# Gated cross-attention block on one core: normalisation moved from GpSimd to VectorE and ScalarE, and a new order of the first loads

## The chip, the cores and the metric

The kernel runs on one core of a Trainium2 chip. The metric is the device time of one execution in microseconds (us). The engines are TensorE (PE; its weight loads are listed as PEld), VectorE (DVE), ScalarE (ACT), GpSimd (POOL) and SyncE (SP). All five run their own instruction stream in order and wait for each other by semaphores.

## The reference, cut to what matters

```python
x = x + tanh(g_xattn) * xattn(layernorm(x), ctx, ctx, w_q, w_k, w_v, w_out, mask)
x = x + tanh(g_ffn)   * ffn(layernorm(x), A_w, B_w, Wq_w, keys)

def xattn(q, k, v, ...):       # 32 heads of 16, in 8 key/value groups
    query, key, value = q @ w_q.T, k @ w_k.T, v @ w_v.T
    scores = where(mask, query.key / 4, min)
    return (softmax(scores) @ value) @ w_out.T

def ffn(x, ...):               # 64 experts of rank 8, the 16 best of a token are used
    gate = softmax over the 16 best of (x @ Wq_w.T) @ keys.T
    return ((x @ A_w.T) * gate) @ B_w.T * 2
```

x is 4 x 256 x 512, the context 4 x 64 x 512, all float32. layernorm is (x - mean) / sqrt(var + 1e-5) over the last axis, without weights.

## The kernel before, in words

A batch of 256 tokens is two tiles of 128 tokens, so there are eight tiles. Every product is a split product: each operand is divided into a rounded part (`_hi`) and what is left (`_lo`), and three matmuls take the place of one. On the way of one tile stand:

- The layer norm of a whole batch. DVE takes the sums (`tile_stats`, `batch_variance`, signal `var_ready`), POOL makes 1/sqrt(var + eps) as `rstd` and then writes the normalised tokens `xn` with one `tensor_scalar` per tile (`normalise`, line 307), and PE transposes them (`tokens_T`) for the query product (`queries`). `xn` and `rstd` have one buffer, so the next batch has to wait for the transposes of the one before.
- The scores (`scores`), one product against the keys spread out by head (`kb_hi`, `kb_lo`, which POOL builds for each batch in `keys`), and one that adds the mask through `q_mask`; the softmax on DVE and ACT; the transposed probabilities times the values (`attention`); the output product and the residual.
- The second layer norm, tile by tile: DVE sums (`stats_of_residual`), POOL's `rstd2`, DVE's `normalise2` (line 774, it writes the buffer named `wq`), PE's `tokens2_T`, and then router, expert columns, gate and expert output.

The order of the work on each engine is written out by hand. The parts that matter here:

- Start. PE runs 48 small matmuls on an identity (`WARM_UP`, line 1119), then the product of `wk` and `ctxT` (line 1123) that makes the keys of all batches, then the transposes of the first two tiles. ACT rounds the first two chunks of `wq`, copies the keys (`k_all_hi`), then the transposed tokens, and so on. DVE prepares `q_mask` from the mask (line 805) right after the variance of batch 0.
- POOL. After batch 0: small constants, the identities in `kb_lo`, the first keys (`first_keys`, line 323), `normalise(1)`, the split of `w_out` (lines 314 and 315, four chunks), the values of batch 0, three chunks of the expert weights `aw`, `keys(1)`, the fourth chunk, `normalise(2)`, `rstd2` of tile 0, the split of `bw`. The loads of `aw` and `bw` are issued by SP when the chunk before has been split (`w_split`).
- In the loop over tiles, POOL does `keys(b + 1)`, then `normalise(b + 2)`, and only then `rstd2` of the tile. So `normalise(3)` stands ahead of `rstd2` of tile 2.
- Loads. SP issues, in order, tile 0 of x, the mask twice, `wk`, `wq` chunks 0 and 2, four small ones, then x, `w_out` and the rest. ACT's queue issues tile 1 of x, `ctxT`, `wq` chunks 1 and 3, `wv`.

## Time and profile before

| | us |
|---|---|
| median of 3 runs | 203.02 (202.62 to 204.19) |
| profiled execution, device time | 203.64 |
| its span in the trace | 201.9 |
| busy in the span: PE / DVE / ACT / POOL | 172.1 / 156.4 / 94.8 / 85.1 |
| mean granted clock of PE | 0.941 |
| shares of the chain that ended last: PE / POOL / DVE / issue / ACT / DMA | 39% / 21% / 19% / 9% / 5% / 4% |

The span is the profiled time from the first to the last instruction; the device time of the same execution is 1.7 us longer. Busy times overlap, so they don't add up to the span. The chain is followed back from the last instruction, at each step to what released it. The granted clock is 1 where TensorE has its full 2.4 GHz and 0.5 where it has 1.2 GHz.

### The profile page before, as it was taken

What the parts mean: (1) busy time and instruction counts of PE and PEld (TensorE: products, weight loads), DVE (VectorE), ACT (ScalarE), POOL (GpSimd) and SP (SyncE); (2) the same over time, 40 slices, a digit from 0 to 9 for tenths busy, and PEclk for the clock granted to TensorE, in tenths of its full rate; (3) what the DMA queues carried; (4) which work ended last, traced back from release to release, by engine and by line L of the source; (5) the groups of instructions that cost most, each with busy time, mean ns of one, the idle gap of its engine ahead of it and who ended that gap; (6) DMA issues with size and microseconds to landing.
All of it is one profiled execution on the core that took longest, in us unless ns stands there. A gap on an engine that the chain in (4) does not pass through costs nothing.

```text
span 201.9 us, 3527 instructions
## 1 busy us (share of the span) xinstructions
PE 172.1 (85%) x1308; PEld 152.6 (76%) x1308; DVE 156.4 (77%) x344; ACT 94.8 (47%) x174; POOL 85.1 (42%) x128
## 2 busy tenths in 40 slices
PE   5399975979284999999649999999799989999893
PEld 5388965967284978999538988998597879769772
DVE  2439899977425999999949599998888999865962
ACT  2049947577031471785306545755374175620310
POOL 7884599998899911760460103820101010011000
PEclk9859997999758899999988999999999999999999
DMA  6995001332010000100001000100010010000002
GB/s 203 302 345 207 0 0 52 127 108 85 0 52 3 0 0 0 55 0 3 0 0 47 7 3 0 52 3 0 0 52 3 0 55 3 0 3 17 35 0 104
DMA packets 5088, 9.72 MB, mean 48 GB/s; under 512 B 960, under 2 KB 960, under 8 KB 4944
## 3 DMA queue, kind: packets, MB, share of 16 engines
q1 hardware_dynamic: 4352, 7.94, 11.0%
q10 hardware_dynamic: 720, 1.57, 2.6%
q8 instruction: 10, 0.16, 0.3%
q14 instruction: 6, 0.05, 0.1%
HBM read 7.41 MB, written 2.10 MB: 47 GB/s over the span
## 4 chain that ended last, share of the span: by engine, by line
PE 39%; POOL 21%; DVE 19%; issue 9%; ACT 5%; DMA 4%; SPq 1%; POOLq 0%; ACTq 0%
PE ps_m L230 6%; POOL xn L307 6%; PE ps_m L231 6%; PE ps_m L232 6%; PE ps_t L982 4%; PE ps_t L1042 4%; DMA wk<-in_wkT 4%; POOL aw_lo L315 3%; POOL wo_lo L315 3%; POOL rstd L297 3%; PE ps_s L230 2%; PE ps_s L232 2%; PE ps_s L231 2%; DVE probs L691 2%; POOL kb_lo L338 2%
## 5 line engine op out<-in xcount | busy, mean ns | idle before, releaser
L433 ACT ACTIVATE probs<-probs 128x512 f32<-128x512 f32 x32 | 20.3, 634 | 34.3 <-DVE probs L691 34.2
L296 POOL TENSOR_SCALAR veps<-mv 128x1 f32<-128x1 f32 (+1 forms) x12 | 2.8, 236 | 66.4 <-DVE mv L768 54.5
L1024 PE MATMUL ps_s<-kb_hi,q_both 128*128 128x256 f32 x64 | 20.4, 340 | 8.7 <-DVE probs L691 4.4
L681 DVE TENSOR_REDUCE smax<-ps_s 128x8 f32<-128x512 f32 x32 | 21.7, 677 | 3.0 <-PE ps_s L1025 2.8
L691 DVE TENSOR_TENSOR probs<-ps_s,smax 128x512 f32<-128x512 f32 x32 | 22.0, 686 | 0.7
L1024 PEld LDWEIGHTS ps_s<-kb_hi,q_both 128*128 128x128 f32 x64 | 14.0, 218 | 10.5 <-issue 5.3
L701 DVE TENSOR_REDUCE den<-probs 128x8 f32<-128x512 f32 x32 | 20.5, 677 | 0.9 <-ACT wk L446 0.9
L1025 PE MATMUL ps_s<-kb_lo,q_mask 128*128 128x256 f32 x64 | 18.4, 309 | 0.0
L230 PE MATMUL ps_m<-aw_hi,x2T_hi 128*128 128x288 f32 x56 | 17.5, 313 | 0.8 <-DVE x2T_lo L640 0.8
L307 POOL TENSOR_SCALAR xn<-x,mv,rstd 128x512 f32<-128x512 f32 x8 | 17.0, 2132 | 0.4
L232 PE MATMUL ps_m<-aw_hi,x2T_lo 128*128 128x288 f32 x56 | 16.7, 297 | 0.0
L231 PE MATMUL ps_m<-aw_lo,x2T_hi 128*128 128x288 f32 x56 | 16.6, 297 | 0.0
L1042 PE MATMUL ps_t<-ident,probs 128*128 128x128 f32 x100 | 15.2, 286 | 0.5 <-ACT probs L433 0.4
L982 PE MATMUL ps_t<-ident,wq 128*128 128x128 f32 x52 | 9.0, 301 | 7.4 <-DVE wq L774 6.8
L439 ACT COPY pT<-ps_t 128x512 f32<-128x512 f32 x14 | 8.1, 586 | 13.2 <-PE ps_t L1042 13.1
L1025 PEld LDWEIGHTS ps_s<-kb_lo,q_mask 128*128 128x128 f32 x64 | 14.0, 219 | 0.1
L1042 PEld LDWEIGHTS ps_t<-ident,probs 128*128 128x128 f32 x100 | 12.2, 147 | 1.8 <-ACT probs L433 0.6
L982 PEld LDWEIGHTS ps_t<-ident,wq 128*128 128x128 f32 x52 | 6.3, 151 | 9.2 <-DVE wq L774 7.9
L338 POOL TENSOR_SCALAR kb_lo<-k_lo,head_of_four 64x256 fp32r<-64x256 f32 x24 | 11.5, 481 | 2.2
L774 DVE TENSOR_SCALAR wq<-x,mv,rstd 128x512 f32<-128x512 f32 x8 | 4.8, 595 | 9.8 <-POOL rstd L297 9.8
L347 POOL TENSOR_SCALAR vb<-wv,half 128x128 f32<-128x128 f32 x8 | 3.1, 394 | 21.4 <-PE ps_m L1057 20.9
L230 PEld LDWEIGHTS ps_m<-aw_hi,x2T_hi 128*128 128x128 f32 x56 | 10.8, 192 | 1.1 <-issue 1.0
(174 smaller groups left out, 534.7 us busy)
## 6 DMA issues: line engine op xcount, KB each, us to landing
out_x<-x SPq DMA_DIRECT2D x8, 256.0 KB, 2.0
x<-in_x SPq DMA_DIRECT2D x3, 512.0 KB, 11.8
w_raw<-in_woT SPq DMA_DIRECT2D x1, 1024.0 KB, 11.2
w_raw<-in_aT SPq DMA_DIRECT2D x4, 256.0 KB, 3.2
w_raw<-in_bT SPq DMA_DIRECT2D x4, 256.0 KB, 3.1
ctxT<-in_ctxT ACTq DMA_DIRECT2D x1, 512.0 KB, 4.6
wq<-in_wqT ACTq DMA_DIRECT2D x2, 256.0 KB, 6.8
wq<-in_wqT SPq DMA_DIRECT2D x2, 256.0 KB, 8.1
```

The costliest lines, as they stand in the source:

```text
L230: pe.matmul(to, lhs_hi, rhs_hi, start=first, stop=False)
L231: pe.matmul(to, lhs_hi, rhs_lo, start=False, stop=False)
L232: return pe.matmul(to, lhs_lo, rhs_hi, start=False, stop=last)
L307: pool.tensor_scalar(xn[:, t, :], x[:, TB * b + t, :], mv[:, t, 0:1], rstd[:, t:t + 1], ALU.subtract, ALU.mult).then_inc(xn_ready, 1)
L433: act.activation(view, view, ACT.Exp).then_inc(exp_done, 1)
L681: dve.reduce_max(smax[:, j, :], score_bank[j][:].rearrange("p (h s) -> p h s", s=CT), AX.X) \
L691: dve.tensor_tensor(bank_probs(t, j).rearrange("p g (h s) -> p g h s", s=CT), score_bank[j][:].rearrange("p (g h s) -> p g h s", g=2, s=CT ...
L701: ins = dve.reduce_sum(den[:, 2 * (j // 2):2 * (j // 2) + 2, (j % 2) * HG:(j % 2 + 1) * HG], bank_probs(t, j).rearrange("p g (h s) -> p g ...
L982: last = pe.transpose(bank[:, P * c:P * (c + 1)], src[:, P * c:P * (c + 1)], ident[:])
L1024: pe.matmul(to, q_both[:, c, g2, cols], kh, start=True, stop=False)
L1025: last = pe.matmul(to, q_mask[:, c, g2, cols], kl, start=False, stop=True)
L1042: last = pe.transpose(pT_bank[t][c][:, P * i:P * (i + 1)], probs[:, t % 2, p // 2, P * (p % 2):P * (p % 2 + 1)], ident[:])
```

## The change

- Tiles 0 and 1 (batch 0) are normalised by DVE, in a `tensor_scalar` per tile that has the form of `normalise2`. The step stands where the `q_mask` step stood; `q_mask` is made later, behind DVE's part of the first keys and ahead of `queries(0, 0)`.
- The tiles of batches 1 to 3 are normalised by ACT, as `x * rstd + shift`, with rstd and shift read from one column per tile. POOL makes shift = -(mean * rstd) in two operations on 128 x 2 numbers (`rstd_batch`). ACT does batch 1 ahead of `exps(0, 0)`, batch 2 behind `probs_T(1, 3)` in tile 0's stage, batch 3 behind `queries_beside_mask` in tile 2's stage. DVE's `batch_variance` now waits for `rstd_ready` in place of `xn_ready`.
- `ctxT` and `wk` are loaded in halves. SP and ACT each issue one half of both right behind their tile of x. The mask goes behind the `wq` chunks on SP. PE's first product waits for each half apart.
- `WARM_UP` is 60 in place of 48.

```diff
--- before.py
+++ after.py
@@ -55,7 +55,7 @@
     SCALE = DH ** -0.5
     SCALING = 32 / 16
     BIG = 3.3895313892515355e38
-    WARM_UP = 48
+    WARM_UP = 60
     TAKEN = -3.0e38
     KB = 3 * HG
 
...
@@ -239,11 +240,12 @@
             xv = x_in.rearrange("b (t p) d -> p (b t) d", p=P)
             ov = out.rearrange("b (t p) d -> p (b t) d", p=P)
             sp.dma_start(x[:, 0:1, :], xv[:, 0:1, :]).then_inc(x_first_s[0], 16)
+            sp.dma_start(ctxT[:, 0:2, :, :], ctxT_in[:, 0:2, :, :]).then_inc(ctx_in_s[0], 16)
+            sp.dma_start(wk[:, 0:2, :], wkT_in[:, 0:2, :]).then_inc(wk_in_s[0], 16)
+            for c in (0, 2):
+                sp.dma_start(wq[:, c, :], wqT_in[:, c, :]).then_inc(wq_in_s[c], 16)
             for h in range(2):
                 sp.dma_start(maskT[CT * h:CT * (h + 1), :], maskT_in).then_inc(mask_in_s, 16)
-            sp.dma_start(wk[:, :, :], wkT_in).then_inc(wk_in_s, 16)
-            for c in (0, 2):
-                sp.dma_start(wq[:, c, :], wqT_in[:, c, :]).then_inc(wq_in_s[c], 16)
             sp.dma_start(wr[:, :], wr_in).then_inc(small_in_s, 16)
             sp.dma_start(keysT[:, :], keysT_in).then_inc(small_in_s, 16)
             sp.dma_start(gates[:, 0:1], g_attn_in.partition_broadcast(P)).then_inc(small_in_s, 16)
...
@@ -296,16 +298,17 @@
                 then(pool.tensor_scalar(veps_, var, EPS, 0.0, ALU.add, ALU.add))
                 return pool.tensor_tensor(out_, veps_, neg_half[:, 0:veps_.shape[1]], ALU.pow)
 
-            def normalise(b):
+            def rstd_batch(b):
                 pool.wait_ge(var_ready, b + 1)
                 if b:
                     pool.wait_ge(xn_ready, TB * b)
-                then(inv_sqrt(rstd[:], veps[:], mv[:, :, 1]))
-                for t in range(TB):
-                    if b:
-                        pool.wait_ge(xT_ready, TB * (b - 1) + t + 1)
-                    pool.tensor_scalar(xn[:, t, :], x[:, TB * b + t, :], mv[:, t, 0:1], rstd[:, t:t + 1],
-                                       ALU.subtract, ALU.mult).then_inc(xn_ready, 1)
+                ins = inv_sqrt(rstd[:], veps[:], mv[:, :, 1])
+                if b == 0:
+                    signal(ins, rstd_ready, 1)
+                    return
+                then(ins)
+                then(pool.tensor_tensor(shift[:], mv[:, :, 0], rstd[:], ALU.mult))
+                signal(pool.tensor_scalar(shift[:], shift[:], -1.0, 0.0, ALU.mult, ALU.add), rstd_ready, b + 1)
 
             def split_weight(hi, lo, loaded, n, of=range(DC)):
 
...
@@ -347,7 +350,7 @@
                     signal(pool.tensor_scalar(vb[:, :, h, :], v[:, b, :, :], half[:, h:h + 1], 0.0,
                                               ALU.mult, ALU.add), vb_done, 2 * b + h + 1)
 
-            normalise(0)
+            rstd_batch(0)
 
             then(pool.memset(half[:], 1.0))
             then(pool.affine_select(out=half[:], in_=half[:], compare_op=ALU.is_ge, fill=0.0,
...
@@ -369,7 +372,7 @@
                 signal(pool.tensor_scalar(kb_lo[rows, :, g2, :, :], ident[rows, rows].unsqueeze(1).unsqueeze(1)
                                           .to_broadcast([CT, DC, HG, CT]), 1.0, 0.0, ALU.mult, ALU.add), key_idents, g2 + 1)
             first_keys()
-            normalise(1)
+            rstd_batch(1)
             split_weight(wo_hi, wo_lo, [wo_in_s] * DC, 0)
             pool.wait_ge(v_done, 4)
             values(0)
...
@@ -383,7 +386,7 @@
                 if s % TB == 1 and b + 1 < B:
                     values(b + 1)
                 if s % TB == 0 and b + 2 < B:
-                    normalise(b + 2)
+                    rstd_batch(b + 2)
                 pool.wait_ge(var2_ready, s + 1)
                 signal(inv_sqrt(rstd2[:], veps2[:], mv2[:, 1:2]), rstd2_ready, s + 1)
                 if s == 0:
...
@@ -394,7 +397,8 @@
         def _(act):
             xv = x_in.rearrange("b (t p) d -> p (b t) d", p=P)
             act.dma_start(x[:, 1:2, :], xv[:, 1:2, :]).then_inc(x_first_s[1], 16)
-            act.dma_start(ctxT[:, :, :, :], ctxT_in).then_inc(ctx_in_s, 16)
+            act.dma_start(ctxT[:, 2:4, :, :], ctxT_in[:, 2:4, :, :]).then_inc(ctx_in_s[1], 16)
+            act.dma_start(wk[:, 2:4, :], wkT_in[:, 2:4, :]).then_inc(wk_in_s[1], 16)
             for c in (1, 3):
                 act.dma_start(wq[:, c, :], wqT_in[:, c, :]).then_inc(wq_in_s[c], 16)
             act.dma_start(wv[:, :, :], wvT_in).then_inc(wv_in_s, 16)
...
@@ -405,6 +409,14 @@
 
             def flat(a):
                 return a.rearrange("p c n -> p (c n)")
+
+            def normalise(b):
+
+                act.wait_ge(rstd_ready, b + 1)
+                act.wait_ge(xT_ready, TB * b)
+                for t in range(TB):
+                    act.activation(xn[:, t, :], x[:, TB * b + t, :], ACT.Identity, scale=rstd[:, t:t + 1],
+                                   bias=shift[:, t:t + 1]).then_inc(xn_ready, 1)
 
             def tokens_T(b, t):
 
...
@@ -513,6 +525,7 @@
             act.activation(tanh_g[:], gates[:], ACT.Tanh).then_inc(tanh_ready, 1)
             act.wait_ge(m_ready, 1)
             copy_hi(aw_hi[:, :, D:D + E], ps_m[2][:, 0:DC * E].rearrange("p (c e) -> p c e", c=DC), m_hi_done)
+            normalise(1)
             exps(0, 0)
             exps(0, 1)
             tokens_T(1, 0)
...
@@ -574,12 +587,15 @@
                     exps(2, 1)
                     probs_T(1, 2)
                     probs_T(1, 3)
+                    normalise(2)
                     denominators(1)
                     exps(2, 2)
                 elif s % TB == 0:
                     queries(b + 1, 1)
                     gated_T(s - 1)
                     queries_beside_mask(b + 1, 1)
+                    if b + 2 < B:
+                        normalise(b + 2)
                     exps(s + 2, 0)
                     exps(s + 2, 1)
                     tokens2_T(s)
...
@@ -654,7 +670,7 @@
             def batch_variance(b):
 
                 if b:
-                    dve.wait_ge(xn_ready, TB * b)
+                    dve.wait_ge(rstd_ready, b)
                 dve.wait_ge(dve_step, stats_step[0])
                 for t in range(TB):
                     ins = dve.bn_aggr(mv[:, t, :], stats[:, t, :])
...
@@ -799,11 +815,10 @@
             for t in range(TB):
                 tile_stats(0, t)
             batch_variance(0)
-            dve.wait_ge(mask_in_s, 32)
-            for g2 in range(2):
-                rows = slice(CT * (1 - g2), CT * (2 - g2))
-                dve.tensor_scalar(q_mask[rows, :, g2, :], maskT[rows, :].unsqueeze(1).to_broadcast([CT, DC, S]),
-                                  1.0, BIG, ALU.subtract, ALU.mult).then_inc(mask_ready, 1)
+            dve.wait_ge(rstd_ready, 1)
+            for t in range(TB):
+                dve.tensor_scalar(xn[:, t, :], x[:, t, :], mv[:, t, 0:1], rstd[:, t:t + 1],
+                                  ALU.subtract, ALU.mult).then_inc(xn_ready, 1)
             split_wq(0)
             dve.wait_ge(k_all_done, 1)
             low(k_all_lo[:], ps_s[0][:, 0:B * CT], k_all_hi[:]).then_inc(k_all_lo_done, 1)
...
@@ -820,6 +835,11 @@
             for hh in range(HG):
                 dve.tensor_scalar(kb_lo[CT:P, :, 1, hh, :], k_lo[CT:P, :, 0, :].bitcast(f32), head_of_four[CT:P, hh:hh + 1],
                                   0.0, ALU.mult, ALU.add).then_inc(kb_lo_first[1], 1)
+            dve.wait_ge(mask_in_s, 32)
+            for g2 in range(2):
+                rows = slice(CT * (1 - g2), CT * (2 - g2))
+                dve.tensor_scalar(q_mask[rows, :, g2, :], maskT[rows, :].unsqueeze(1).to_broadcast([CT, DC, S]),
+                                  1.0, BIG, ALU.subtract, ALU.mult).then_inc(mask_ready, 1)
             queries(0, 0)
             for t in range(TB):
                 tile_stats(1, t)
...
@@ -1117,9 +1137,10 @@
             pe.wait_ge(consts, 1)
             for i in range(WARM_UP):
                 last = pe.matmul(ps_s[2][:, 0:P], ident_bf[:], ident_bf[:], start=True, stop=True)
-            pe.wait_ge(ctx_in_s, 16)
-            pe.wait_ge(wk_in_s, 16)
             for c in range(DC):
+                if c % 2 == 0:
+                    pe.wait_ge(ctx_in_s[c // 2], 16)
+                    pe.wait_ge(wk_in_s[c // 2], 16)
                 last = pe.matmul(ps_s[0][:, 0:B * CT], wk[:, c, :], ctxT[:, c, :, :].rearrange("p b s -> p (b s)"),
                                  start=c == 0, stop=c == DC - 1)
             last.then_inc(k_all_ready, 1)
```

On DVE at the start, in the kernel before, from the first sums (`stats`) to the second batch's variance:

```order
L650 BN_STATS stats<-x 128x6 x2
L660 BN_AGGR mv<-stats 128x2 x2
L805 TENSOR_SCALAR q_mask<-maskT 64x4x256 x2
L640 TENSOR_TENSOR wq_lo<-wq,wq_hi 128x512
L640 TENSOR_TENSOR k_all_lo<-ps_s,k_all_hi 128x256
L640 TENSOR_TENSOR xT_lo<-ps_t,xT_hi 128x4x128 x2
L640 TENSOR_TENSOR wq_lo<-wq,wq_hi 128x512 x3
L816 CAST k_hi<-ps_m 128x512 x2
L821 TENSOR_SCALAR kb_lo<-k_lo,head_of_four 64x4x64 x4
L640 TENSOR_TENSOR q_both<-ps_m,q_both 64x2x256 x2
L650 BN_STATS stats<-x 128x6 x2
L660 BN_AGGR mv<-stats 128x2 x2
```

The same place on DVE in the changed kernel:

```order
L666 BN_STATS stats<-x 128x6 x2
L676 BN_AGGR mv<-stats 128x2 x2
L820 TENSOR_SCALAR xn<-x,mv,rstd 128x512 x2
L656 TENSOR_TENSOR wq_lo<-wq,wq_hi 128x512
L656 TENSOR_TENSOR k_all_lo<-ps_s,k_all_hi 128x256
L656 TENSOR_TENSOR xT_lo<-ps_t,xT_hi 128x4x128 x2
L656 TENSOR_TENSOR wq_lo<-wq,wq_hi 128x512 x3
L831 CAST k_hi<-ps_m 128x512 x2
L836 TENSOR_SCALAR kb_lo<-k_lo,head_of_four 64x4x64 x4
L841 TENSOR_SCALAR q_mask<-maskT 64x4x256 x2
L656 TENSOR_TENSOR q_both<-ps_m,q_both 64x2x256 x2
L666 BN_STATS stats<-x 128x6 x2
```

The two `xn` steps are new, and `q_mask` has moved from the third row to the tenth, ahead of the query parts and the second batch's sums.

On POOL in the kernel before, around the normalisation of batch 1 (`kb_hi` are the first keys, `wo` is `w_out`):

```order
L323 TENSOR_SCALAR kb_hi<-k_hi,head_of_four 128x4x64 x8
L296 TENSOR_SCALAR veps<-mv 128x2
L297 TENSOR_TENSOR rstd<-veps,neg_half 128x2
L307 TENSOR_SCALAR xn<-x,mv,rstd 128x512 x2
L314 TENSOR_SCALAR wo_hi<-w_raw 128x512
```

and in the changed kernel:

```order
L326 TENSOR_SCALAR kb_hi<-k_hi,head_of_four 128x4x64 x8
L298 TENSOR_SCALAR veps<-mv 128x2
L299 TENSOR_TENSOR rstd<-veps,neg_half 128x2
L310 TENSOR_TENSOR shift<-mv,rstd 128x2
L311 TENSOR_SCALAR shift<-shift 128x2
L317 TENSOR_SCALAR wo_hi<-w_raw 128x512
```

Two 128 x 512 steps went and two 128 x 2 steps came. The same holds at the two later places, behind the fourth `aw` chunk and behind `keys(2)`.

## Rows read from the trace of the kernel before

**Rows 1.** The chain of waits in order of time: start us, us, what.

```profile
2.43 7.36 DMA wk<-in_wkT
9.92 3.75 PE ps_s L1123 x8
...
25.12 0.24 POOL veps L296
...
26.29 4.15 POOL xn L307 x2
30.52 0.62 POOL wo_hi L314
...
57.48 4.15 POOL xn L307 x2
61.92 0.59 POOL rstd L297
62.54 0.97 DVE wq L774
...
99.49 4.15 POOL xn L307 x2
...
104.53 0.56 DVE wq L774
```

**Rows 2.** DMA issues: out<-in, queue, count, KB each, us from issue to landing.

```profile
ctxT<-in_ctxT ACTq DMA_DIRECT2D x1, 512.0 KB, 4.6
...
wq<-in_wqT SPq DMA_DIRECT2D x2, 256.0 KB, 8.1
...
maskT<-in_maskT SPq DMA_DIRECT2D x2, 16.0 KB, 5.7
```

**Rows 3.** Windows: us, then busy us of PE, PEld, DVE, ACT, POOL, PE's clock, DMA share, GB/s.

```profile
5.50:6.00 0.50, 0.50 (x11) 0.50 (x10) 0.02 (x1) 0.00 (x0) 0.24 (x1) 1.00 0.91 140
...
6.60:9.00 2.40, 0.01 (x1) 0.00 (x0) 0.61 (x1) 0.00 (x0) 2.29 (x3) 1.00 0.95 333
9.00:13.50 4.50, 3.58 (x9) 2.75 (x10) 2.32 (x3) 1.14 (x2) 3.93 (x10) 0.50 0.96 346
...
65.30:101.50 36.20, 34.09 (x281) 30.92 (x280) 35.10 (x80) 19.55 (x35) 16.31 (x25) 0.98 0.02 8
...
104.60:108.00 3.40, 2.87 (x9) 2.48 (x10) 3.37 (x6) 1.79 (x3) 0.00 (x0) 0.50 0.00 0
```

**Rows 4.** Timeline: start us, us, engine, line, op, out<-in, count, [idle before <-releaser].

```profile
6.01 0.73 POOL L297 TENSOR_TENSOR rstd<-veps,neg_half 128x2 f32<-128x2 f32 x1
...
8.39 2.27 DVE L805 TENSOR_SCALAR q_mask<-maskT 64x1024 fp32r<-64x1024 uint8 x2 [2.87 <-DMA maskT<-in_maskT]
...
21.91 1.39 DVE L640 TENSOR_TENSOR q_both<-ps_m,q_both 64x512 fp32r<-64x512 f32 x2 [0.77 <-ACT q_both L404]
...
23.33 1.29 DVE L650 BATCH_NORM_STATS2 stats<-x 128x6 f32<-128x512 f32 x2
...
65.28 0.69 DVE L640 TENSOR_TENSOR x2T_lo<-ps_t,x2T_hi 128x512 fp32r<-128x512 f32 x1 [0.47 <-ACT x2T_hi L404]
...
100.78 0.18 DVE L768 BATCH_NORM_AGGREGATE mv<-stats 128x2 f32<-128x6 f32 x1
...
101.93 0.40 PE L232 MATMUL ps_m<-bw_hi,zgT_lo 128*128 128x512 f32 x1
...
106.90 0.63 PE L232 MATMUL ps_m<-bw_hi,zgT_lo 128*128 128x512 f32 x1
```

**Rows 5.** Waits from 0 to 70 us: who waited for whom, us, times, longest.

```profile
DVE wq L774 <- POOL rstd L297: 5.5, 1, 5.5
...
DVE smax L681 <- PE ps_s L1025: 2.8, 1, 2.8
```

**Rows 6.** Costliest groups: line, engine, op, out<-in, count | busy, mean ns | idle before.

```profile
L433 ACT ACTIVATE probs<-probs 128x512 f32<-128x512 f32 x32 | 20.3, 634 | 34.3 <-DVE probs L691 34.2
L296 POOL TENSOR_SCALAR veps<-mv 128x1 f32<-128x1 f32 (+1 forms) x12 | 2.8, 236 | 66.4 <-DVE mv L768 54.5
```

More of the change, by code:

```diff
@@ L94, in gated_cross_attention_kernel @@
         half = sb("half", [P, 2])
+        shift = sb("shift", [P, TB])
         neg_half = sb("neg_half", [P, TB])
@@ L194, in gated_cross_attention_kernel @@
         aw_in_s, bw_in_s = ([sem(f"{n}_loaded{c}") for c in range(DC)] for n in ("aw", "bw"))
-        ctx_in_s, wk_in_s, wv_in_s, mask_in_s, small_in_s = (
-            sem(n) for n in ("ctx_loaded", "wk_loaded", "wv_loaded", "mask_loaded", "small_loaded"))
+        ctx_in_s, wk_in_s = ([sem(f"{n}_loaded{h}") for h in range(2)] for n in ("ctx", "wk"))
+        wv_in_s, mask_in_s, small_in_s = (sem(n) for n in ("wv_loaded", "mask_loaded", "small_loaded"))
         pool_step = sem("pool_step")
@@ L210, in gated_cross_attention_kernel @@
         dve_step = sem("dve_step")
-        var_ready = sem("var_ready")
+        var_ready, rstd_ready = sem("var_ready"), sem("rstd_ready")
         xn_ready, xT_ready, xT_hi_done, xT_lo_done = (sem(n) for n in ("xn_ready", "xT_ready", "xT_hi_done", "xT_lo_done"))
```

## The prediction, made before the changed kernel had run

> **What bounds the kernel now.** I read the chain of waits first, in order of time [rows 1]. It has three parts. From 2.4 to 15 us it is a load and TensorE: `wk` lands at 9.8 us, and the keys' product takes 3.75 us behind it. From 25.1 to 62.5 us the chain is POOL without a break: it goes from the variance of batch 1 through two normalisations and all weight splits to the `rstd` that DVE's second norm of tile 0 waits for. After that it runs over DVE and PE, with one more piece of POOL at 99.5 us. Three rows of `xn` of 4.15 us lie on it; the fourth, batch 0's, is hidden behind `wk`.
>
> Second, the windows [rows 3]. PE is idle from 6.6 us, its granted clock is still 1.00 until 9.0, then 0.50, so the keys' product runs at 1.2 GHz. From 65.3 to 101.5 us DVE is busy 35.1 of 36.2 us: there nothing but DVE's own start time matters. Third, the waits [rows 5]: before 70 us DVE waits 5.5 us for POOL's `rstd` and 2.8 us for scores that themselves wait for POOL's keys. This is the room that a shorter POOL chain can use, 8.3 us.
>
> **Part by part.** *The loads.* `wk` lands 7.4 us after its issue [rows 1], while `ctxT`, twice its size, takes 4.6 us [rows 2]. On SP `wk` stands behind two mask loads, 16 KB each, that take 5.7 us to land, and from 5.5 to 6.0 us all engines together move 140 GB/s where later they move 333 to 346 [rows 2, 3]. In the change, x (512 KB), `ctxT` (512) and `wk` (256) are first on both queues, 1,280 KB. `ctxT` was in at 5.8 us, with 1,040 KB issued up to it; the other 240 KB at 333 GB/s are 0.7 us: about 6.6 us. Bounds: 5.8 us (as `ctxT` now) and 9.8 us (as `wk` now). I take 6.6, since no mask row stands in the way.
>
> *Warm-up.* 12 more matmuls; 11 fit in 0.5 us late in the warm-up [rows 3], so 0.55 us, and PE is done at 7.2 us. The warm-up, not the load, then sets the start, and there is no idle gap in which the clock falls. The product takes half of 3.75, 1.9 us, at the full clock, and ends at 9.1 instead of 13.7 us; at 0.50 it would end at 11.0.
>
> *First tiles.* `rstd` is there at 6.75 us [rows 4]. DVE's two `xn` at 0.56 to 0.97 each (the two durations of the same form, [rows 1]) end between 7.9 and 8.7 us, ahead of 9.1: no cost. The SBUF page of the Trainium skill ("SBUF — State Buffer", on the two sides of the memory) says that DVE and GpSimd lock a shared port pair against each other for whole instructions. The row of 0.97, taken as POOL began a split, fits that, against 0.56 beside an idle POOL; here the longer one is hidden as well. The `wq` chunks now take 8.1 us from issue; their place in the sum of bytes moves up, and I expect the first two at 7.7 us, in time for ACT's roundings ahead of the key copy at 9.1. So transposes, their copies and the query products come 4.6 us earlier by the product, and 0.5 us more since the eight transposes (1.7 us now) run at the full clock: 5.1 us.
>
> *`q_mask` moved.* It costs DVE 2.27 us [rows 4], now free. In its new place DVE is ready at 21.91 - 0.77 = 21.14 before, so 16.0 now; the mask steps end at 18.3, and the query parts, which started at 21.91 [rows 4], start at 18.3: earlier by 3.6, not 5.1. They and the sums of batch 1 (1.29 us) set POOL's start. Mask, `wk`, x and `w_out` are in long before. **Term 1: 3.6 us.**
>
> *POOL's `xn`.* From `veps` to the first split took 30.52 - 25.12 = 5.40 us [rows 1]. Now: `veps` and `rstd` with gaps 1.17 (26.29 - 25.12), and two 128x2 steps. Their nearest row is `veps` itself, 0.24 us and 0.08 of gap each; `rstd`, 0.73, is the upper bound. So 1.8 us (up to 2.8): 3.6 us less (down to 2.6). The same at 57.5 us. **Term 2: 7.1 us** (5.2 to 7.6). The cover for POOL's new pace: loads of `aw` and `bw` are issued by POOL's own splits and move with them; the scores of tile 1 and the values that it must wait for come 3.6 us earlier too, where POOL comes 7.2 earlier, and `values(0)` was begun at once, so at most some tenths are lost. DVE's 8.3 us of waits hold 7.1 us, with 1.2 left. What is late next is DVE itself.
>
> *ACT's `xn`.* Six of them. The nearest row is the exponential, 0.63 us for 128x512 [rows 6]. The page "ScalarE: Activation LUTs" of the Trainium skill (on what a table load and an ACTIVATE cost) says that each operand read from a column adds 93 ns, so an estimate by it is 0.8 us. ACT waits 34 us in all for DVE in front of its exponentials [rows 6]. Batch 1's pair lies in such a gap, batch 2's in front of `denominators(1)`, where ACT had 1.2 us idle. In tile 2's stage ACT must wait for `shift` (about 100 us in the old time) and comes to `exps(4, 0)` 1.3 us late, which PE wants only 8 us later. No cost.
>
> *Clock around 63 us.* With PE idle less, the transposes and the copy that DVE waited 0.47 us for [rows 4] are there in time. **Term 3: 0.5 us.** From there DVE is solid to 101.5.
>
> *Tile 2's stage.* The variance of its second norm is ready at 100.96 us [rows 4], but POOL is in `xn` until 103.6, and DVE's norm starts at 104.53 [rows 1]. POOL needs 62.54 - 61.92 + 0.32 = 0.94 us for `veps` and `rstd`, with hops 1.1: the norm starts at 102.05. **Term 4: 2.5 us.** The gap in PE behind 102.3 us shrinks with it, from 2.8 to some tenths, and the stretch of 0.50 clock at 104.6 us [rows 3] should go. Six 512-column matmuls at 0.63 a record overlap to 0.43 each, at the full clock to 0.23 (0.63 against 0.40 a record, [rows 4]), 1.0 us over those that were slow, and 0.3 for the transposes. DVE waits for PE there soon after. **Term 5: 1.3 us** (0 if the clock falls all the same).
>
> Sum: 3.6 + 7.1 + 0.5 + 2.5 + 1.3 = 15.0 us. The profiled execution would go from 203.64 to 188.6 (span 186.9); it lies 0.6 above the median, so the median goes from 203.02 to **188.0 us**.
>
> **Rivals.** *A: the start gains nothing.* `wk` comes late in halves too, say at 9.8 us, the upper bound. PE then cools as before, the product ends at 13.7, and `q_mask` in its new place makes DVE 1.5 us late (21.14 + 2.27 against 21.91). Terms 2 to 5 stay: 203.0 + 1.5 - 11.4 = 193.1 us. For it: the bytes ahead of `wk` are hardly fewer. The Trainium skill says in "DMA: Bandwidth & Descriptors" (issuing engine by pattern, queues and rings) that SP's and ACT's queues run on the same 16 engines in turns, so that spreading a load over both saves issue time only. By that rule halves as such bring nothing, and only the mask's new place and the order count. Against it: `ctxT`'s 4.6 us and the dip to 140 GB/s. Between A and the forecast lies a product on time at 1.2 GHz, some 190 us. Chance of A and this middle: 0.22.
>
> *B: a new bound in the middle.* POOL comes 11 us earlier, but DVE has 1.2 us of slack only, and an ACT pair in the wrong place (1.3 to 1.6 us each, three pairs) or a fall of the clock in a new gap eats part: two such losses give 191 to 192 us. Chance 0.15.
>
> *C: more comes.* Fewer gaps keep the clock up past 113 us, and the start gives its full 5.1 us if POOL's chain is not held by `q_mask`: 185 to 186 us. Chance 0.10.
>
> *D: slower than before, by TensorE's clock.* The stretches at 0.50 lie behind PE's idle gaps. The new waits, ACT's `xn` in front of the transposes of batches 1 and 3, could make gaps that bring such stretches into the part behind 65 us. A us at 0.50 costs about 0.45 us (1.3 us of the 3.4 where DVE shares the bound, up to a half where PE is alone). It would turn the sign from 15.0 / 0.45 = 33 us of additional low clock on, and 205.5 us is reached with 39. Against it: the same PE work in less time leaves fewer gaps. Chance 0.03.
>
> **Chances and range.** Forecast (186 to 190) 0.50, A with its middle 0.22, B 0.15, C 0.10, D 0.03. The range 184.8 to 193.5 takes in the forecast with the bounds of terms 1, 2 and 5, B, most of C and most of A. Two runs of this kernel that differ by under 1% can't be told apart. Faster by over 1%: 0.94; within 1%: 0.03; slower: 0.03.
>
> **What would show it.** In the profile of the changed kernel: the keys' product starts at about 7.2 us, right behind the warm-up, with clock 1.00 (A: it waits for `wk` or `ctxT`). The variance of batch 1 at 21.4 and the first `wo` split at about 23.2 us (Term 1, 2). DVE's first second norm near 51.8 us in place of 62.5; POOL no longer its last releaser by more than about 1 us. In tile 2's stage DVE waits under 0.6 us for `rstd` and no stretch of 0.50 follows. ACT's `xn` take 0.6 to 0.8 us and nobody waits for them long. I am wrong if DVE shows new idle time between 40 and 52 us, or if the transposes of the first tiles wait for `wq` by way of ACT.

## The result, and the profile after

The changed kernel takes **190.39 us** (median of 4 runs, 190.03 to 191.18) where the kernel before takes 203.31 (4 runs beside it): a ratio of 0.937 with a 95% interval of 0.932 to 0.942. The forecast was 188.0 with a range of 184.8 to 193.5. The profiled execution, 191.18 us with a span of 189.5, is the slowest of the four. Two later series of the same kernel, on two other occasions, gave 189.06 and 189.20.

First the page of the kernel after: busy times, the slices of POOL and of TensorE's clock, and the chain by engine.

```profile
PE 167.4 (88%) x1320; PEld 147.3 (78%) x1320; DVE 156.5 (83%) x346; ACT 98.9 (52%) x180; POOL 69.7 (37%) x126
...
POOL 7637489988889207801301048201010100101000
PEclk9999998589999999999999999999999999999999
...
PE 47%; DVE 35%; ACT 5%; DMA 5%; issue 4%; POOL 2%; ACTq 1%; POOLq 0%; DVEq 0%
```

POOL's share of the chain fell from 21% to 2%, DVE's rose from 19% to 35%. DVE's busy time is what it was; POOL lost 15.4 us, which is eight `xn` of some 2 us less the `shift` steps.

Where the chain begins now is in its first pieces (start us, us, what):

```profile
2.19 8.85 DMA wq<-in_wqT
...
11.06 0.62 ACT wq_hi L408
...
12.48 1.29 DVE xT_lo L656 x2
13.77 1.80 DVE wq_lo L656 x3
...
18.17 0.81 DVE q_mask L841
```

The keys' product, which followed `wk` in one piece of 3.75 us [rows 1], now comes in two. From the timeline of PE (start us, us, engine, line, op, out<-in, count, [idle before <-releaser]):

```profile
7.01 1.10 PE L1144 MATMUL ps_s<-ctxT,wk 128*128 128x256 f32 x4
9.84 1.10 PE L1144 MATMUL ps_s<-ctxT,wk 128*128 128x256 f32 x4 [1.73 <-DMA wk<-in_wkT]
10.78 1.04 PE L1002 MATMUL ps_t<-ident,xn 128*128 128x128 f32 x8
```

and the loads behind it, from the DMA issues (KB, us from issue to landing):

```profile
wq<-in_wqT SPq DMA_DIRECT2D x2, 256.0 KB, 8.3
wq<-in_wqT ACTq DMA_DIRECT2D x2, 256.0 KB, 9.1
...
wk<-in_wkT SPq DMA_DIRECT2D x1, 128.0 KB, 5.2
wk<-in_wkT ACTq DMA_DIRECT2D x1, 128.0 KB, 8.0
```

The first half started on time and at the full clock. ACT's half of `wk` landed 2.8 us after SP's, and ACT's first chunk of `wq`, the second of the four, only at 11.04 us.

POOL at batch 1 and at the first second norm, from its timeline:

```profile
23.10 0.23 POOL L298 TENSOR_SCALAR veps<-mv 128x2 f32<-128x2 f32 x1 [2.32 <-issue]
23.41 0.72 POOL L299 TENSOR_TENSOR rstd<-veps,neg_half 128x2 f32<-128x2 f32 x1
24.21 0.20 POOL L310 TENSOR_TENSOR shift<-mv,rstd 128x2 f32<-128x2 f32 x1
24.50 0.19 POOL L311 TENSOR_SCALAR shift<-shift 128x2 f32<-128x2 f32 x1
24.77 0.62 POOL L317 TENSOR_SCALAR wo_hi<-w_raw 128x512 fp32r<-128x512 f32 x1
...
52.87 0.23 POOL L298 TENSOR_SCALAR veps<-mv 128x1 f32<-128x1 f32 x1 [0.17 <-DVE mv L784]
```

From `veps` to the first split it is 1.67 us where it was 5.40 [rows 1]. At 52.87 us POOL waits for DVE, by 0.17 us. DVE's own rows there:

```profile
41.66 1.39 DVE L656 TENSOR_TENSOR q_both<-ps_m,q_both 64x512 fp32r<-64x512 f32 x2 [3.34 <-ACT q_both L408]
...
53.93 0.80 DVE L790 TENSOR_SCALAR wq<-x,mv,rstd 128x512 f32<-128x512 f32 x1
...
92.96 0.55 DVE L790 TENSOR_SCALAR wq<-x,mv,rstd 128x512 f32<-128x512 f32 x1 [0.48 <-POOL rstd L299]
```

The wait of 5.5 us for `rstd` at tile 0 [rows 5] is gone, and that of tile 2 is 0.48 where it was 2.99. In its place stands a wait of 3.34 us for the second batch of queries. PE's granted clock was 0.50 from 32.2 to 39.0 us, while it made them.

### The profile page after: what moved, and what is told of

It is laid out like the page before. It is cut to its first block, busy times and chain, and to the rows that moved or that the text cites. A ratio compares the mean times of both kernels' runs of the same rounds, so it can differ in the third digit from the quotient of the medians.

```text
span 189.5 us, 3563 instructions
## 1 busy us (share of the span) xinstructions
PE 167.4 (88%) x1320; PEld 147.3 (78%) x1320; DVE 156.5 (83%) x346; ACT 98.9 (52%) x180; POOL 69.7 (37%) x126
## 4 chain that ended last, share of the span: by engine, by line
PE 47%; DVE 35%; ACT 5%; DMA 5%; issue 4%; POOL 2%; ACTq 1%; POOLq 0%; DVEq 0%
PE ps_m L231 7%; PE ps_m L232 7%; PE ps_m L233 7%; DMA wq<-in_wqT 5%; PE ps_t L1062 5%; DVE probs L707 4%; DVE q_both L656 4%; DVE smax L697 4%; PE ps_t L1002 4%; PE ps_m L1077 3%; PE ps_s L231 3%; PE ps_s L233 2%; PE ps_s L232 2%; DVE x L776 2%; DVE stats L783 2%
## 5 line engine op out<-in xcount | busy, mean ns | idle before, releaser
L1044 PE MATMUL ps_s<-kb_hi,q_both 128*128 128x256 f32 x64 | 18.2, 312 | 6.0 <-DVE probs L707 6.0
L1044 PEld LDWEIGHTS ps_s<-kb_hi,q_both 128*128 128x128 f32 x64 | 12.3, 192 | 7.7 <-DVE probs L707 7.1
L1045 PE MATMUL ps_s<-kb_lo,q_mask 128*128 128x256 f32 x64 | 16.6, 287 | 0.0
L1062 PEld LDWEIGHTS ps_t<-ident,probs 128*128 128x128 f32 x100 | 11.7, 144 | 3.7 <-ACT probs L445 1.2
L1045 PEld LDWEIGHTS ps_s<-kb_lo,q_mask 128*128 128x128 f32 x64 | 12.4, 194 | 0.1
L231 PE MATMUL ps_m<-xT_hi,wq_hi 128*128 128x256 f32 x32 | 10.6, 330 | 0.0
L232 PEld LDWEIGHTS ps_m<-aw_lo,x2T_hi 128*128 128x128 f32 x56 | 10.6, 188 | 0.0
L233 PEld LDWEIGHTS ps_m<-aw_hi,x2T_lo 128*128 128x128 f32 x56 | 10.5, 188 | 0.0
L439 ACT CAST q_mask<-q_both 64x512 fp32r<-64x512 f32 x16 | 9.9, 618 | 0.3
```

What stands on the lines that cost most here:

```text
L231: pe.matmul(to, lhs_hi, rhs_hi, start=first, stop=False)
L232: pe.matmul(to, lhs_hi, rhs_lo, start=False, stop=False)
L233: return pe.matmul(to, lhs_lo, rhs_hi, start=False, stop=last)
L439: act.copy(q_mask[rows, 2 * j:2 * j + 2, g2, :], q_both[rows, 2 * j:2 * j + 2, g2, :]).then_inc(q_mask_done, 1)
L1044: pe.matmul(to, q_both[:, c, g2, cols], kh, start=True, stop=False)
L1045: last = pe.matmul(to, q_mask[:, c, g2, cols], kl, start=False, stop=True)
```

## The experiments

**The theory** I started from: the gain is POOL's `xn` of batches 1 to 3 (terms 2 to 5, 11.4 us) plus a start that is worth 3.6 us only if the loads, PE and DVE's `xn` are all early. **Its rivals**: the loads give nothing (what they bring is hidden), or they give their 3.6 us by themselves; and for the 2.4 us that the first measurement lies above the forecast, a cause in the change (halves, the mask, the warm-up) against one that comes and goes. Ratios are to the kernel before, run beside each series (203.48, 202.84 and 203.41 us).

### The two parts, one at a time

**again**: the changed kernel, unedited. 

> The changed kernel once more, to see which of its rows come again. Theory 1 (one lagging share of a load): the ACT half of wk landed at 9.7 us, 2.8 us after SP's half, because one of its 16 shares came late, and that lag changes from execution to execution; then the keys' product starts at 7.0 us again, and its second half starts somewhere between 7.6 and 9.8 us. Rival (order of the queue): it is late each time, 9.5 to 10 us. Theory 2 (clock): the stretch at 0.50 from 32.2 to 39.0 us is not there each time; without it DVE's first second norm comes about 1 us earlier than 53.9 us and the run is some 0.8 us shorter. The time: 190.4 us, within 0.5.

Measured: 189.06 us, ratio 0.931 (0.928 to 0.935), span 187.2.

```profile
6.75 1.95 PE L1144 MATMUL ps_s<-ctxT,wk 128*128 128x256 f32 x8
...
23.22 0.62 POOL L317 TENSOR_SCALAR wo_hi<-w_raw 128x512 fp32r<-128x512 f32 x1
...
38.01 1.39 DVE L656 TENSOR_TENSOR q_both<-ps_m,q_both 64x512 fp32r<-64x512 f32 x2 [1.20 <-ACT q_both L408]
...
51.32 0.95 DVE L790 TENSOR_SCALAR wq<-x,mv,rstd 128x512 f32<-128x512 f32 x1 [0.95 <-POOL rstd L299]
```

Here the product runs in one piece, and the first split starts at the 23.2 us of the forecast. What was late in the first profile comes and goes with the execution. That this is all of the 1.3 us between the two series isn't shown, and 189.06 lies below the 190.4 within 0.5 that was expected: the three runs of the first series that have no trace took 190.03 to 190.43 us at a mean clock of 0.99 to 1.00, and the six here took 188.84 to 190.05.

**norm_only**: the three changes of `xn` alone. The loads, their order, 48 warm-up matmuls and the place of the `q_mask` step (now behind DVE's `xn`) are those of before.

```diff
-            sp.dma_start(ctxT[:, 0:2, :, :], ctxT_in[:, 0:2, :, :]).then_inc(ctx_in_s[0], 16)
-            sp.dma_start(wk[:, 0:2, :], wkT_in[:, 0:2, :]).then_inc(wk_in_s[0], 16)
...
             for h in range(2):
                 sp.dma_start(maskT[CT * h:CT * (h + 1), :], maskT_in).then_inc(mask_in_s, 16)
+            sp.dma_start(wk[:, :, :], wkT_in).then_inc(wk_in_s[0], 16)
```

> The changed kernel with the loads, their waits, the 48 warm-up matmuls and the place of q_mask as in the kernel before (q_mask right behind DVE's two xn). Theory (POOL's chain): the move of xn carries nearly all of the gain. The start stays (variance of batch 1 at 25.0 us), POOL's first wo step comes at 26.8 instead of 30.5 us, the second norm of tile 0 at 55.2 to 55.5 instead of 62.5, that of tile 2 at 94.5 to 95.0, time 191.5 to 193 us. Rival (the loads carry half): 196 to 198 us.

Measured: 192.14 us, 0.946 (0.941 to 0.951). `wk` lands as late as before, and PE waits for it:

```profile
8.53 1.41 DVE L823 TENSOR_SCALAR q_mask<-maskT 64x1024 fp32r<-64x1024 uint8 x2 [0.69 <-DMA maskT<-in_maskT]
...
10.14 2.80 PE L1142 MATMUL ps_s<-ctxT,wk 128*128 128x256 f32 x8 [2.75 <-DMA wk<-in_wkT]
```

So this version is 11.3 us faster than the kernel before, and the new loads, with 60 matmuls and the new place of `q_mask`, bring 3.1 more. The 11.3 isn't all of terms 2 to 5 (11.4 forecast): in this profile POOL starts batch 1 at 24.39 us, 0.73 earlier than before, since the product took 2.80 us and not 3.75. The granted clock fell at 11.1 us in this execution and at 9.0 in that of before. From there to the end the profile gains 10.9.

**loads_only**: the new loads, 60 matmuls and the new place of `q_mask`; all `xn` on POOL.

```diff
-            rstd_batch(0)
+            normalise(0)
...
-            rstd_batch(1)
+            normalise(1)
```

> The kernel before with the new loads, the 60 warm-up matmuls and the new place of q_mask, but all xn on POOL. Theory (POOL's chain): POOL's two xn of batch 0 end at about 11.3 us, so the transposes start there; the variance of batch 1 at about 23.3 us in place of 25.0, everything behind it 1.5 to 2 us earlier up to 62 us, the stall of tile 2's stage as before: 201 to 202 us. Rival (the loads carry half): 196 to 198 us. A third reading, that q_mask in its new place eats the start's gain without the moved xn: 203 us, no change.

Measured: 202.86 us, 0.997 (0.994 to 1.001): next to nothing. Its timeline shows why.

```profile
7.08 4.15 POOL L308 TENSOR_SCALAR xn<-x,mv,rstd 128x512 f32<-128x512 f32 x2
11.28 0.66 PE L984 MATMUL ps_t<-ident,xn 128*128 128x128 f32 x4 [1.31 <-POOL xn L308]
13.06 2.49 POOL L370 TENSOR_SCALAR kb_lo<-ident 64x1024 fp32r<-64x1024 f32 x2
13.20 3.49 DVE L642 TENSOR_TENSOR wq_lo<-wq,wq_hi 128x512 fp32r<-128x512 f32 x3
...
24.32 0.25 DVE L662 BATCH_NORM_AGGREGATE mv<-stats 128x2 f32<-128x6 f32 x2
```

The product was done at 9.5 us, but the second tile's transposes waited for POOL's `xn` until 11.3. And POOL's constants, pushed behind, then met DVE's three `wq_lo`: 3.49 us, where the timeline of the changed kernel has 1.89 (1.80 of it on the chain above). Batch 1's variance came at 24.57 us, 0.4 earlier than before. The time is the "no change" of the third reading, not the 201 to 202 us of the theory.

**pool0**: the changed kernel, with batch 0's two `xn` on POOL again.

```diff
                 if b == 0:
                     signal(ins, rstd_ready, 1)
+                    for t in range(TB):
+                        pool.tensor_scalar(xn[:, t, :], x[:, t, :], mv[:, t, 0:1], rstd[:, t:t + 1],
+                                           ALU.subtract, ALU.mult).then_inc(xn_ready, 1)
                     return
```

> The changed kernel with one thing undone: the first two tiles (batch 0) are normalised by POOL again, 1.8 us each by the rows of before, and DVE goes on to tiles 2 and 3's sums. Theory A (the first tiles stand at the head of the chain: DVE's xn is worth what the product and the tokens wait): the first transposes of tokens come 2 to 3 us later, q_mask is made beside POOL's steps (2.27 us again), var(1) comes 1.5 to 3 us later, 190.5 to 192 us. Theory B (what counts is POOL freed of batches 1 and 2 alone, the start being hidden behind the operands' landing): within 0.5 us of the changed kernel, 189.0 to 189.7 us.

Measured: 191.93 us, 0.945 (0.941 to 0.949), as theory A had it. The same two prices stand in its timeline:

```profile
11.20 0.70 PE L1000 MATMUL ps_t<-ident,xn 128*128 128x128 f32 x4 [1.34 <-POOL xn L308]
...
13.16 3.45 DVE L658 TENSOR_TENSOR wq_lo<-wq,wq_hi 128x512 fp32r<-128x512 f32 x3
...
19.06 1.77 DVE L839 TENSOR_SCALAR q_mask<-maskT 64x1024 fp32r<-64x1024 uint8 x2
```

They add up: DVE's second `xT_lo` ends 1.0 us later than in the first repeat and `wq_lo` takes 1.6 longer, and DVE comes to `q_mask` 2.5 us later. One thing in it was wrong: `q_mask` takes 1.77 us, not 2.27. It stands beside POOL's first keys here, and stood beside `xn` before.

Together: no part 1, loads alone 0.997, `xn` alone 0.946, everything but batch 0's `xn` on DVE 0.945, everything 0.931. Early loads and DVE's `xn` of batch 0 bring 3 us together; the loads bring at most 0.6 without it (the interval takes in nothing). What DVE's `xn` brings without the loads was not run apart. The trace of the kernel before suggests nothing: POOL's two `xn` ended at 11.4 us there, ahead of the product at 13.7. That is the theory; both rivals on the loads fall.

### What of the loads matters

**warm48**: `WARM_UP = 48` in place of 60. 

> The changed kernel with 48 warm-up matmuls. Theory: the product is bound by the loads (second half from 9.75 us), so the 12 matmuls, which end at 6.9 us, only fill a gap; without them PE is idle from about 6.3 us to 6.9 and the clock stays at 1.00: time as with 60, within 0.3 us. Rival (the clock hangs on them): the clock falls to 0.50 before the transposes, as in the kernel before, and the run is 1 to 2 us longer.

Measured: 189.24 us, 0.931 (0.928 to 0.935): the count is worth nothing that can be measured. The product starts at 6.72 us, right behind the 48th matmul.

**again2**: the changed kernel, unedited, beside the next three. 

> The changed kernel once more, beside the next three. Time 189 to 190.5 us; the keys' product starts at 6.7 to 7.0 us, its second half at once or, with a lagging share, up to 3 us later.

Measured: 189.20 us, 0.933 (0.929 to 0.937). ACT's half of `wk` was late here too (7.3 us to landing, so 9.0 us), and the variance of batch 1 came 0.9 us later than in the first repeat. But the product started only at 8.21 us, not at the 6.7 to 7.0 expected: the 60 warm-up matmuls took 6.28 us here, and 4.84 and 4.83 in the two profiles above. By an estimate from these rows either of the two alone would have put its end at 10.1 to 10.2 us.

**whole**: `ctxT` in one load on ACT's queue, `wk` in one on SP's, everything else as changed.

```diff
-            sp.dma_start(ctxT[:, 0:2, :, :], ctxT_in[:, 0:2, :, :]).then_inc(ctx_in_s[0], 16)
-            sp.dma_start(wk[:, 0:2, :], wkT_in[:, 0:2, :]).then_inc(wk_in_s[0], 16)
+            sp.dma_start(wk[:, :, :], wkT_in).then_inc(wk_in_s[0], 16)
...
-            act.dma_start(ctxT[:, 2:4, :, :], ctxT_in[:, 2:4, :, :]).then_inc(ctx_in_s[1], 16)
-            act.dma_start(wk[:, 2:4, :], wkT_in[:, 2:4, :]).then_inc(wk_in_s[1], 16)
+            act.dma_start(ctxT[:, :, :, :], ctxT_in).then_inc(ctx_in_s[0], 16)
```

> The changed kernel with ctxT whole on ACT's queue and wk whole on SP's, so nothing is halved, but wk still stands behind x alone, with the mask behind the wq chunks. Theory (what stood ahead of wk on its queue): wk lands by 6.5 us and ctxT, 768 KB deep on its queue, by 6 to 7 us; the product starts at about 7 us and the time is that of the changed kernel within 0.5 us. Rival (the halves do it): one of the two is in at 8 us or later, the time is 1 to 2.5 us longer.

Measured: 188.61 us, 0.930 (0.926 to 0.934), and in the last series **whole2**, the same kernel. 

> The kernel with the keys' operands as one load on each queue once more, as the neighbour on this chip of the next three. Expected 188.3 to 189.3 us, as in its first run (188.61).

 It took 188.81, 0.929 (0.926 to 0.933). The halves bring nothing. Whole loads are perhaps 0.5 us better; the intervals overlap.

The profile of whole2 shows what the warm-up can do to the start:

```profile
2.09 6.28 PE L1137 MATMUL ps_s<-ident_bf 128*128 128x128 bf16 x60 [2.09 <-POOL ident_bf L288]
8.21 1.95 PE L1142 MATMUL ps_s<-ctxT,wk 128*128 128x256 f32 x8
```

Both operands were in at 6.6 us (`ctxT`, issued at 1.2, took 5.4), and the product stood behind the warm-up until 8.21. In the single records of a trace the small matmuls start 107 ns apart at first and 56 ns apart later. The step from one to the other came 2.8 us behind the first matmul where 60 of them took 4.8 us and 5.8 us behind it here. The trace has no clock record ahead of that step, so the 1.00 that the windows print there isn't a reading. It cost little here, since ACT's second rounding of `wq` waited for its chunk until 9.38 us, and the copy of the keys behind it came at 10.19. A warm-up of 48 with whole loads was not run.

**mask_early**: the two mask loads right behind tile 0 of x on SP, and the `q_mask` step right behind DVE's `xn`.

```diff
             sp.dma_start(x[:, 0:1, :], xv[:, 0:1, :]).then_inc(x_first_s[0], 16)
+            for h in range(2):
+                sp.dma_start(maskT[CT * h:CT * (h + 1), :], maskT_in).then_inc(mask_in_s, 16)
             sp.dma_start(ctxT[:, 0:2, :, :], ctxT_in[:, 0:2, :, :]).then_inc(ctx_in_s[0], 16)
```

> The changed kernel with the two mask loads back in second place on SP and q_mask right behind DVE's two xn, where DVE waits for the first wq chunk. Theory (Term 1's loss is q_mask's place): the mask's bytes cost the loads little, q_mask falls into DVE's idle time from 7.7 us, and the query parts, then the variance of batch 1, come 1.0 to 1.3 us earlier than in the changed kernel (not 1.8, since ACT's part of the queries is then awaited); 0.5 to 1 us shorter. Rival (the mask ahead of wk made it late): wk's SP half lands 1.5 to 3 us later and the product with it; 1 to 2 us longer.

Measured: 192.93 us, 0.950 (0.945 to 0.955), 3.7 us above the changed kernel beside it: the rival, at twice its price. Its loads:

```profile
ctxT<-in_ctxT ACTq DMA_DIRECT2D x1, 256.0 KB, 3.7
ctxT<-in_ctxT SPq DMA_DIRECT2D x1, 256.0 KB, 7.3
wk<-in_wkT ACTq DMA_DIRECT2D x1, 128.0 KB, 4.9
wk<-in_wkT SPq DMA_DIRECT2D x1, 128.0 KB, 7.7
maskT<-in_maskT SPq DMA_DIRECT2D x2, 16.0 KB, 4.8
```

and what PE made of it:

```profile
10.89 2.04 PE L1144 MATMUL ps_s<-ctxT,wk 128*128 128x256 f32 x4 [2.83 <-DMA wk<-in_wkT]
```

32 KB of mask in front cost SP's halves of `ctxT` and `wk` 3.6 and 2.8 us from issue to landing against ACT's. They were also issued 1.2 and 1.4 us later than in again2, since SP spends 1.16 us on issuing the two mask loads, so SP's half of `wk` landed at 10.8 us and not at 6.3. So of the new order it is the mask's place that counts. The dip of the transfer rate that the prediction took as the mask's is another matter. It stands in the windows of the changed kernel as well, where no packet of the mask starts before 8.3 us (us, busy us of the engines, clock, DMA share, GB/s):

```profile
5.50:6.00 0.50, 0.50 (x13) 0.50 (x11) 0.00 (x0) 0.00 (x0) 0.35 (x2) 1.00 1.01 137
6.00:6.50 0.50, 0.50 (x13) 0.50 (x11) 0.00 (x0) 0.00 (x0) 0.50 (x1) 1.00 0.73 178
```

### What bounds the middle now

**stats_first**: the sums and the variance of batch 1 ahead of `q_mask` and the query parts on DVE.

```diff
+            for t in range(TB):
+                tile_stats(1, t)
+            batch_variance(1)
             dve.wait_ge(mask_in_s, 32)
```

> The changed kernel with the sums and the variance of batch 1 ahead of q_mask and the query parts on DVE. Theory (POOL's chain is still the bound up to tile 0's second norm, with 0.95 us of slack): POOL starts its rstd when the first keys are done, 2 us earlier; the second norm of tile 0 comes 0.7 to 1.0 us earlier, then DVE itself is the bound: 0.7 to 1 us shorter. Rival (DVE is the bound there already): no change, within 0.3 us.

Measured: 190.29 us, 0.939 (0.934 to 0.944), no gain on the 189.20 beside it where 0.7 to 1 was expected. The variance came 3.6 us earlier (18.46 us for 22.09) and the first split 2.7 us earlier, but POOL then waited (engine, line, for whom: us, times, longest):

```profile
POOL vb L350 <- ACT wv L539: 2.1, 1, 2.1
```

and the second norm of tile 0 started at 51.60 us (52.28 in the neighbour). POOL's next supplier, the values that ACT copies, is as tight as its first. Why the time is longer while this row is earlier stays open: six runs spread from 188.99 to 191.53, and the profile is of the fastest of them (span 187.3), while that of its neighbour again2 is of the slowest of its six (189.66).

**mask_pool**: `q_mask` made by POOL ahead of its first keys, on top of the whole loads.

```diff
+            pool.wait_ge(mask_in_s, 32)
+            for g2 in range(2):
+                rows = slice(CT * (1 - g2), CT * (2 - g2))
+                signal(pool.tensor_scalar(q_mask[rows, :, g2, :], maskT[rows, :].unsqueeze(1).to_broadcast([CT, DC, S]),
+                                          1.0, BIG, ALU.subtract, ALU.mult), mask_ready, g2 + 1)
             first_keys()
```

> q_mask is made by POOL, in front of its first_keys, instead of by DVE ahead of the query parts; the keys' operands as one load on each queue. Theory A (DVE is what the first query batch waits for, since it stands for the mask and then makes q_mask for 1.4 to 1.8 us): DVE's first q_both starts when ACT's does, its query parts and so the sums of batch 1 end about 1.5 us sooner, var(1) and the norm2 of tile 0 come 1 us sooner or more, 187.3 to 187.9 us. Theory B (POOL sets the middle: its first_keys and then its weights are what norm2 follows from): first_keys starts later by the step's time on POOL (1 to 2 us), rstd_batch(1) follows it instead of var(1), and the gain is eaten: 188.3 to 189.5 us.

Measured: 191.51 us, 0.942 (0.939 to 0.946): theory B's mechanism, at a price outside both expectations.

```profile
11.75 7.36 POOL L376 TENSOR_SCALAR q_mask<-maskT 64x1024 fp32r<-64x1024 uint8 x2
19.21 4.49 POOL L325 TENSOR_SCALAR kb_hi<-k_hi,head_of_four 128x256 fp32r<-128x256 f32 x8
23.78 0.23 POOL L297 TENSOR_SCALAR veps<-mv 128x2 f32<-128x2 f32 x1
```

I had priced the step at 1 to 2 us. It takes 7.36, against 1.41 to 1.78 on DVE in these runs (2.27 before). POOL's chain starts 1.9 us later than in whole2 (21.89), and the span is 1.9 us longer. DVE gained 0.8 us (its first `q_both` at 17.91 for 18.68), and nobody needed it.

**fill**: on the whole loads, small matmuls without use where PE stands idle.

```diff
             scores(0, 3)
+            for i in range(14):
+                pe.matmul(ps_m[0][:, 0:P], ident_bf[:], ident_bf[:], start=True, stop=True)
             probs_T(0, 0)
+            for i in range(30):
+                pe.matmul(ps_m[0][:, 0:P], ident_bf[:], ident_bf[:], start=True, stop=True)
             scores(1, 0)
```

> As the first of this series, with 14 matmuls without use ahead of probs_T(0,0) and 30 ahead of scores(1,0), where PE waits and where the low clock of 30.1 to 36.9 us stood in one run. Theory A (the clock falls because PE stands idle there, and costs DVE the wait for q_both(1,0)): the clock stays at 1.00 from 28 to 37 us, the wait of q_both(1,0) is near 1.2 instead of 2.7 us, and the time is 0.3 to 0.8 us shorter. Theory B (POOL's kb(1) sets the middle, so that PE's clock there costs nothing): the clock stays up and the time is the same within 0.3 us. If the filling itself gets in the way, the wait of q_both(1,0) grows and the kernel is slower.

Measured: 188.91 us, 0.930 (0.926 to 0.934), against 188.81 without. The clock stayed at 1.00 from 24 to 40 us where whole2 had 0.50 from 28.4 to 35.2, and the second queries came earlier, yet:

```profile
38.30 1.39 DVE L654 TENSOR_TENSOR q_both<-ps_m,q_both 64x512 fp32r<-64x512 f32 x2 [1.20 <-ACT q_both L406]
...
51.69 0.95 DVE L788 TENSOR_SCALAR wq<-x,mv,rstd 128x512 f32<-128x512 f32 x1 [1.04 <-POOL rstd L298]
```

DVE was a microsecond early and waited it out for POOL: 51.69 us against 51.76 in whole2. That is theory B: POOL still sets the middle, and DVE has 1 us in hand. The clock counts there only once it costs more than that. From the first `w_out` split to the second norm of tile 0 it is 28.1 to 28.3 us in seven of the profiles (again, again2, warm48, whole2, fill, pool0, mask_pool), and 29.16 in the first profile and 29.11 in whole, where the clock fell to 0.50 as late as 30.1 or 32.2 us and stayed there for 6.8 us. In whole2 a stretch of the same length began at 28.4 and cost nothing. What counts is how late it begins: 4.8 us behind the first split in whole2, 5.5 in norm_only (28.57 us for the same piece), 7.4 in the two with 29.1 and 7.7 in mask_early (29.47). In stats_first, where POOL waited 2.1 us for the values, the piece is 30.1.

## Why the prediction was right, step by step

The steps, as gains in us between the same marks of the profile, against before [rows 1, 4]; the sums are the gains of the span, 12.4 and 14.7:

| step | predicted | first profile | again |
|---|---|---|---|
| Term 1: POOL starts batch 1 (`veps`, 25.12 before) | 3.6 | 2.02 | 3.57 |
| Term 2: batch 1's `xn` off POOL | 3.6 | 3.73 | 3.73 |
| Term 2: from the first split to the second norm of tile 0 | 3.5 | 2.86 | 3.92 |
| Term 3: from there to `x2T_lo` | 0.5 | 0.57 | 0.22 |
| Term 4: to the second norm of tile 2 | 2.5 | 2.39 | 2.41 |
| Term 5: to the end | 1.3 | 0.83 | 0.85 |
| sum | 15.0 | 12.4 | 14.7 |

**The mechanism held at each step**, and in the repeat so did the sizes, but for terms 3 and 5. Term 3 came to 0.22 there, with the granted clock at 0.50 from 52.6 to 56.1 us and DVE waiting 0.25 us for the copy; in the first profile it was 0.57 without such a stretch. That term 1 came out at 3.57 is partly luck: DVE reached `q_mask` at 16.53 us and not at 16.0, and the step took 1.78 us and not 2.27, so both errors cancel at 18.3.

**What lies between 188.0 and 190.4.** The first profile lost 1.6 us in term 1 and 0.6 in the middle, and 0.5 is term 5. Term 1 failed at its load: I took 6.6 us for all operands, and ACT's half of `wk` landed at 9.7. By the packets of that half, 122 of 128 had landed at 6.6 us, and the last six came from 6.6 to 9.2. That is the middle between forecast and rival A ("some 190 us"), except that PE was at the full clock. I had also named as my error "if the transposes of the first tiles wait for `wq` by way of ACT". In part they did: the chain of the first profile begins with `wq`, whose second chunk landed at 11.04 us, while I had the first two at 7.7. Even in the repeat ACT's first rounding waited for `wq` until 8.88 us. So three things arrive at the start close together, in the repeat `xn` at 7.8, the product at 8.7 and the first `wq` chunks at 8.9 us. The gain can't be better than the latest of them. The middle's 0.6 us is the clock stretch above, a small case of rival B. Of the four runs of the first series only one has a trace, so that the other three were late for the same reason isn't shown.

**The mask.** That `wk` was held by the mask loads ahead of it was right (mask_early). Its second support, the dip to 140 GB/s, was not: the dip is there without them. The Trainium skill's rule in "DMA: Bandwidth & Descriptors", that spreading a load over both queues adds no bandwidth, was rightly weighed: halves and whole loads take about the same time here (189.1 to 190.4 against 188.6 and 188.8), and the mask's place counts, as the prediction said beside the rule.

**Warm-up.** Its twelve matmuls were costed 0.55 us, at the rate of late in the warm-up, as what sets the start. In the first repeat that held: the product follows the 60th matmul at 6.75 us, with the last operand in at 6.7. In the first profile it was the load (7.01 us). In again2, whole2, fill and mask_pool the faster rate came late, the warm-up lasted 6.3 us, and the product started at 8.2 to 8.3. The estimate had no such case. It cost little because the `wq` chunks were about as late.

**`q_mask` in its new place** was costed 2.27 us and took 1.77: beside POOL's keys it is quicker than beside `xn`, and in norm_only, beside POOL's small steps, it takes 1.41. So part of its old cost was probably POOL's.

**POOL and ACT.** The rows of the tile `xn` (duration in ns, min/median/max):

```profile
L418 ACT ACTIVATE xn<-x,shift,rstd x6: 798/810/826, 24.7 to 91.6; 128x512 f32<-128x512 f32 x6
L820 DVE TENSOR_SCALAR xn<-x,mv,rstd x2: 541/543/545, 6.6 to 7.1; 128x512 f32<-128x512 f32 x2
```

ACT's 0.81 us agrees with the estimate of 0.8 worked out from "ScalarE: Activation LUTs" of the Trainium skill (what an ACTIVATE costs with operands from a column), and not with the 0.63 of the exponential. The longest wait for either is PE's, of 1.1 us. The two `shift` steps took 0.20 and 0.19, below the 0.24 that I took. The forecast that DVE has only 1.2 us of slack was right within 0.3: DVE waits 0.95 us for POOL in the first repeat and 1.05 in the second.

**Term 5** was 0.45 too large. The clock did stay up behind tile 2 and the 512-column matmuls run at 0.40 us a record, as expected. The piece with them, from tile 2's `x2T_lo` to the second norm of tile 3, went from 17.28 to 16.24 us, the 1.0 of the forecast. The 0.3 for the transposes didn't come: from the norm to `x2T_lo` it is 2.39 and 2.38. The rest is 0.2 longer than before; its cause stays open.

**The rivals.** C (185 to 186) came in no run; the start's 5.1 us can't be had by moving `q_mask`, as stats_first and mask_pool show. D did not come: in no profile of the changed kernel does a stretch of low clock stand between 56.1 and 187 us.

## What to carry to other kernels

When a chain of one engine is cut, price the gain by the marks at which each engine takes over from the next, and look for inputs that arrive together: here the new loads were worth 0.6 us at most alone, and 3 us together with DVE's `xn`. Small loads that nobody needs at once belong behind the large ones on the same queue. An engine freed from the chain moves its other work too: POOL's constants, when pushed behind `xn`, ran beside DVE's `wq_lo`, which took 1.6 us longer. A warm-up can hold back the work that it is meant for: in whole2 the product stood 1.6 us behind its operands, though other inputs were nearly as late.
